# A binary-weight convolution kernel: five taps of the first nine blocks summed on TensorE, sums brought out by ScalarE, statistics scaled in one step

**Profiler page.** The page is one execution under the profiler, slowest core; times in us unless marked ns, Lnnn a source line. Parts: engine busy times, 40 slices in busy tenths (PEclk is TensorE's granted clock), DMA queues, the critical chain, the costliest instruction groups (busy, mean ns, idle before and its releaser), DMA issues.

```text
span 2091.2 us, 32905 instructions
## 1 busy us (share of the span) xinstructions
PE 1979.9 (95%) x10732; PEld 958.1 (46%) x10732; DVE 1847.9 (88%) x2140; ACT 1234.9 (59%) x2113; POOL 1660.4 (79%) x789
## 2 busy tenths in 40 slices
PE   4778999999999999999999999999999999999999
PEld 1333444444444444444444444444444444444455
DVE  6788989899998989989889998989989898999866
ACT  5656566575656657565665756657565665755431
POOL 4666888888888888888888887888878888888861
PEclk9889999999999999999999999999999999999999
DMA  4100201102020020202002020110202002000011
GB/s 176 59 3 9 89 27 48 68 27 90 28 89 18 28 90 27 89 27 89 29 27 89 27 90 28 53 63 27 90 27 89 18 28 89 27 27 27 33 39 54
DMA packets 36161, 108.07 MB, mean 52 GB/s; under 512 B 2960, under 2 KB 30704, under 8 KB 31984
## 3 DMA queue, kind: packets, MB, share of 16 engines
q1 hardware_dynamic: 35952, 105.55, 13.1%
HBM read 54.16 MB, written 51.38 MB: 50 GB/s over the span
## 4 chain that ended last, share of the span: by engine, by line
PE 71%; DVE 13%; ACT 7%; issue 6%; POOL 2%; DMA 0%; SPq 0%; ACTq 0%; DVEq 0%; POOLq 0%
PE PS L995 54%; PE PS L961 5%; ACT JUNK_X L471 4%; DVE PROD L714 4%; PE PS L976 4%; PE PS L950 3%; PE PS L1098 3%; POOL X L442 2%; DVE WZ L749 1%; DVE HL L757 1%; PE PS L1020 1%; ACT PS L540 1%; DVE PROD L716 1%; DVE PS L729 1%; DVE PROD L735 1%
## 5 line engine op out<-in xcount | busy, mean ns | idle before, releaser
L995 PE MATMUL PS<-HL,CW 128*128 128x456 f16 (+1 forms) x7560 | 1551.2, 354 | 18.2 <-DVE HL L757 15.0
L442 POOL TENSOR_TENSOR X<-X,PROD 128x912 f32<-128x912 f32 x618 | 1311.6, 2122 | 105.8 <-POOL X L442 49.6
L995 PEld LDWEIGHTS PS<-HL,CW 128*128 128x128 f16 x7560 | 710.1, 97 | 741.1 <-issue 96.0
L529 ACT ACTIVATE WH<-PS,B,MASK 96x456 f16<-96x456 f32 x336 | 243.8, 726 | 342.6 <-PE PS L961 340.6
L471 ACT ACTIVATE JUNK_X<-X 128x784 f16<-128x784 f32 (+1 forms) x464 | 410.9, 888 | 10.5 <-POOL X L442 10.5
L714 DVE TENSOR_TENSOR PROD<-PS,XN 128x2736 f32<-128x2736 f32 x112 | 336.4, 3004 | 46.5 <-PE PS L976 38.1
L442 POOL TENSOR_TENSOR X<-PROD 128x912 f32<-128x912 f32 x103 | 219.2, 2128 | 182.7 <-DVE PROD L714 182.7
L721 DVE TENSOR_TENSOR PROD<-PS,XN 128x1824 f32<-128x1824 f32 x112 | 230.1, 2055 | 76.1 <-PE PS L976 48.4
L518 ACT ACTIVATE T<-PS,BNF 64x228 f16<-64x228 f32 x224 | 120.2, 536 | 285.6 <-PE PS L950 282.7
L749 DVE SCALAR_TENSOR_TENSOR WZ<-PS,B,WH 96x456 f16<-96x456 f32 x336 | 228.4, 680 | 22.5 <-ACT WH L529 22.0
L716 DVE TENSOR_TENSOR PROD<-PS,XN 128x1824 f32<-128x1824 f32 x112 | 229.5, 2049 | 4.6 <-PE PS L976 4.6
(11 more groups left out here) (79 smaller groups left out, 1038.9 us busy)
## 6 DMA issues: line engine op xcount, KB each, us to landing
out_dram<-X SPq DMA_DIRECT2D x111, 448.0 KB, 2.9
X<-x_dram SPq DMA_DIRECT2D x30, 1568.0 KB, 9.9
X<-x_dram SPq DMA_DIRECT2D x4, 784.0 KB, 6.5
X<-conv_w_dram SPq DMA_DIRECT2D x1, 2304.0 KB, 11.6
out_dram<-X SPq DMA_DIRECT2D x2, 224.0 KB, 2.1
X<-w2t_dram SPq DMA_DIRECT2D x1, 144.0 KB, 7.3
SEL<-sel_dram SPq DMA_DIRECT2D x1, 72.0 KB, 6.7
GAVG<-group_avg_dram SPq DMA_DIRECT2D x1, 64.0 KB, 8.1
```

The costliest lines, as they stand in the source:

```text
L442: pool.tensor_tensor(acc, PROD[:, 0, :, :] if i == 1 else acc, PROD[:, k, :, :], ALU.add).then_inc(added, 2 if i == 1 else 1)
L529: act.activation(WH[:, buf, :], PS[0:TPT * WROWS, WTILE, 0:WIDE], ACT.Identity, bias=B2[:, 2, i:i + 1], scale=MASK[:, :]).then_inc(high_re ...
L995: ins = pe.matmul(PS[:, CONV + o, rows], CW[:, t, k, P * o:P * (o + 1)], HL[:, h, t, tap_of(b, k)][:, rows], start=first, stop=last)
```

**Starting point.**

| | before |
|---|---|
| median of 3 runs | 2093.98 us (2092.93 to 2097.34) |
| profiled execution, its own time | 2093.03 us |
| its span in the trace | 2091.2 us |
| PE busy | 1979.9 us (95%) |
| DVE busy | 1847.9 us (88%) |
| POOL busy | 1660.4 us (79%) |
| ACT busy | 1234.9 us (59%) |
| granted TensorE clock, 0 to 45 us | 1.00 |
| granted TensorE clock, 60 to 75 us | 0.77 |
| granted TensorE clock, 125 to 150 us | 0.81 |
| granted TensorE clock, 200 to 250 us | 1.00 |
| PE busy in 125 to 150 us | 17.54 us |
| PE busy in 200 to 225 us | 25.00 us |
| one-element statistics step L680, mean of 2 in 30 to 176 us | 0.214 us |

**Task.**

```python
# x: (16, 256, 56, 56) float32
def layer0(x):                      # x is already normalised
    t = relu(bn(einsum('bchw,oc->bohw', x, w1)))            # 64 channels
    weight = einsum('bchw,oc->bohw', t, w2) + b2            # 16 groups x 9 taps
    patches = the 9 shifted copies of zero-padded x
    return (weight * patches).sum(over the 9 taps)
def layer1(x):
    scale = mean(abs(w), axis=(1, 2, 3))
    return conv3x3(x, scale * sign(w))
x = x + layer0(gn(x))
x = x + layer1(gn(x))
```

**Patch.**

- Early blocks: TensorE sums taps 0 to 4 (two matmuls each, of two fp32 passes). Taps 0 and 1 come at the first position, taps 2, 3 and 4 at the second; before, two at each.
- ScalarE writes that sum plus the mean to `X1` (`early_sum`), and GpSimd adds taps 5, 6, 7, 8 to it, in that order; the vector engine's `final_term` is left out in these blocks.
- Six dummy matmuls run on TensorE from the first piece of x on, four more after the first group average; their result isn't used.
- `scale_and_bias` multiplies the factor (`XSCALE` or `XCONV`) into the scale at once and writes `NORM_UP` directly; the two-element scaling at its end is gone, for every image.

```diff
--- before.py
+++ after.py
@@ -132,7 +132,6 @@
         SD = sb("SD", [P, 2])
         RS0 = sb("RS0", [P, 2])
         TMP = sb("TMP", [P, 2])
-        NORM = sb("NORM", [P, 2, 2, 2])
         NORM_UP = sb("NORM_UP", [P, 2, 2, 2])
         BACK = sb("BACK", [P, 2, 2])
         CSW = sb("CSW", [P, 3, KT])
@@ -200,8 +199,8 @@
         LAST = spare[:, KT * TAPS * KT * P + P:KT * TAPS * KT * P + P + KT * WIDE].rearrange("p (t s) -> p t s", t=KT)
         W2D = spare[:, KT * TAPS * KT * P + P + KT * WIDE:][:, 0:TAPS * WROWS]
         W2F = spare[:, KT * TAPS * KT * P + P + KT * WIDE + TAPS * WROWS:][:, 0:TAPS * WROWS]
-        TENSOR_TAPS = (0, 2, 4, 6)
-        POOL_TAPS = (1, 3, 5, 7)
+        TENSOR_TAPS = (0, 1, 2, 3, 4)
+        POOL_TAPS = (5, 6, 7, 8)
         EARLY = NB + CONV_LAG
         PRODUCED = (3, 3, 3, 5, 6, 5, 8, 8, 9)
@@ -391,18 +390,13 @@
             def sum_block_early(g, acc):
-                terms = [PROD[:, k, :, :] for k in POOL_TAPS]
-                if g > 0:
-                    pool.wait_ge(added, g * SUMS)
-                pool.wait_ge(prod_done, g * TAPS + PRODUCED[POOL_TAPS[1]])
-                pool.tensor_tensor(acc, terms[0], terms[1], ALU.add).then_inc(added, 2)
-                for i in range(2, len(terms)):
-                    pool.wait_ge(added, g * SUMS + i)
-                    pool.wait_ge(prod_done, g * TAPS + PRODUCED[POOL_TAPS[i]])
-                    pool.tensor_tensor(acc, acc, terms[i], ALU.add).then_inc(added, 1)
-                pool.wait_ge(added, g * SUMS + len(terms))
                 pool.wait_ge(last_ready, g + 1)
-                pool.tensor_tensor(acc, acc, LAST, ALU.add).then_inc(added, SUMS - len(terms))
+                for i, k in enumerate(POOL_TAPS):
+                    if g + i > 0:
+                        pool.wait_ge(added, g * SUMS + i)
+                    pool.wait_ge(prod_done, g * TAPS + PRODUCED[k])
+                    pool.tensor_tensor(acc, acc, PROD[:, k, :, :] if k < SUMS else LAST, ALU.add
+                                       ).then_inc(added, 1 if i + 1 < len(POOL_TAPS) else SUMS - i)
             def sum_abs(i):
@@ -554,6 +548,14 @@
                 act.activation(CW[:, :, :, :].rearrange("p t k o -> p (t k o)")[:, part], WRAW[:, part], ACT.Sign
                                ).then_inc(signs_ready, 1)
                 act.activation(WRAW[:, part], WRAW[:, part], ACT.Abs).then_inc(abs_ready, 1)
+
+            def early_sum(g, parity, j):
+
+                if (g, j) == (NB, 0):
+                    act.wait_ge(abs_summed, 1)
+                act.wait_ge(tensor_added, (g + 1) * len(TENSOR_TAPS))
+                act.activation(X1[:, parity, :, wide_of(j)], EARLY_SUM, ACT.Identity, bias=BACK[:, parity, 1:2], scale=1.0
+                               ).then_inc(last_ready, 1)
             def root(kind, n):
                 act.wait_ge(chain[kind], n * STEPS + 6)
@@ -612,6 +614,8 @@
                         split(im.n - 1, 1 - im.parity, 1, 1)
                     if j == 0 and im.before:
                         root(1, im.n - 1)
+                    if im.here and early(im.n * NB + j):
+                        early_sum(im.n * NB + j, im.parity, j)
                     if isinstance(im.n, int) and im.n == 0 and j < SIGN_PARTS:
                         signs(j)
@@ -671,28 +675,29 @@
                 s = n * STEPS
                 one = slice(kind, kind + 1)
-                scale, bias = NORM[:, kind, parity, 0:1], NORM[:, kind, parity, 1:2]
+                scale, bias = NORM_UP[:, kind, parity, 0:1], NORM_UP[:, kind, parity, 1:2]
+                up = XCONV if kind else XSCALE
                 dve.wait_ge(sd_ready[kind], n + 1)
                 link(dve.reciprocal(RS0[:, one], SD[:, one]), kind, s + 7)
                 link(dve.tensor_scalar(TMP[:, one], RS0[:, one], RS0[:, one], VAR[:, one], ALU.mult, ALU.mult), kind, s + 8)
                 link(dve.tensor_scalar(MSQ[:, one], TMP[:, one], -0.5, 1.5, ALU.mult, ALU.add), kind, s + 9)
-                link(dve.tensor_scalar(scale, RS0[:, one], MSQ[:, one], None, ALU.mult), kind, s + 10)
-                link(dve.tensor_scalar(bias, GRP[:, kind, 0:1], scale, -1.0, ALU.mult, ALU.mult), kind, s + 11)
+                link(dve.tensor_scalar(scale, RS0[:, one], MSQ[:, one], up, ALU.mult, ALU.mult), kind, s + 10)
                 if kind == 0:
-                    dve.tensor_scalar(BACK[:, parity, 0:1], VAR[:, one], scale, 1.0 / XSCALE, ALU.mult, ALU.mult)
+                    dve.tensor_scalar(BACK[:, parity, 0:1], VAR[:, one], scale, 1.0 / (XSCALE * up), ALU.mult, ALU.mult)
                     dve.tensor_copy(BACK[:, parity, 1:2], GRP[:, kind, 0:1])
-                dve.tensor_scalar(NORM_UP[:, kind, parity, :], NORM[:, kind, parity, :], XCONV if kind else XSCALE,
-                                  None, ALU.mult).then_inc(chain[kind], 1)
+                dve.tensor_scalar(bias, GRP[:, kind, 0:1], scale, -1.0, ALU.mult, ALU.mult).then_inc(chain[kind], 2)
             def slots_free(g, row):
                 taps = range(TPT * row, min(TPT * row + TPT, SUMS))
                 if early(g) or (isinstance(g, int) and g == EARLY):
                     if g > 0:
-                        dve.wait_ge(tensor_added, (g - 1) * len(TENSOR_TAPS)
-                                    + max(TENSOR_TAPS.index(k) + 1 for k in taps if k in TENSOR_TAPS))
-                        dve.wait_ge(added, (g - 1) * SUMS + max(2, *(POOL_TAPS.index(k) + 1 for k in taps if k in POOL_TAPS)))
+                        if row < 2:
+                            dve.wait_ge(tensor_added, (g - 1) * len(TENSOR_TAPS)
+                                        + max(TENSOR_TAPS.index(k) + 1 for k in taps if k in TENSOR_TAPS))
+                        if row > 0:
+                            dve.wait_ge(added, (g - 1) * SUMS + max(POOL_TAPS.index(k) + 1 for k in taps if k in POOL_TAPS))
                 elif later(g - 1):
                     dve.wait_ge(added, (g - 1) * SUMS + TPT * row + len(taps))
@@ -868,9 +873,6 @@
                         low_half(n - 1, 1, 1)
                     if j == 0 and im.before:
                         group_variance(1, n - 1)
-                    if im.here and early(g):
-                        dve.wait_ge(tensor_added, (g + 1) * len(TENSOR_TAPS))
-                        final_term(g, parity, LAST, EARLY_SUM)
                     if j == 4 and im.after:
                         scale_and_bias(0, n + 1, 1 - parity)
@@ -1021,8 +1023,16 @@
                                         start=k == TENSOR_TAPS[0], stop=k == TENSOR_TAPS[-1])
                     ins.then_inc(tensor_added, 1)
+            def keep_clock(count):
+
+                for _ in range(count):
+                    pe.matmul(PS[:, BCAST, 0:BLK], X[:, 0, 0, 0:P], X[:, 0, 0, 0:BLK], start=True, stop=True)
+
+            pe.wait_ge(first_loaded[0], 16)
+            keep_clock(6)
             pe.wait_ge(consts_loaded, 16 * CONSTS)
             group_average(0, 0)
+            keep_clock(4)
             pe.wait_ge(chain[0], 3)
             hidden(0, 0)
             pe.wait_ge(consts_ready, SETUP)
@@ -1059,7 +1069,7 @@
                     if nxt:
                         weight_tile(next_g, 0, next_buf)
                     if im.here and early(g):
-                        add_products(g, 0, 2)
+                        add_products(g, 0, 1)
                     if j == 4 and im.after:
                         pe.wait_ge(t_ready, g + 2)
                         group_average(0, n + 1)
@@ -1077,7 +1087,7 @@
                     if nxt:
                         weight_tile(next_g, 1, next_buf)
                     if im.here and early(g):
-                        add_products(g, 4, 6)
+                        add_products(g, 2, 3, 4)
                     if c:
                         convolve(c[0], c[2], 58, 72)
                     if isinstance(n, int) and (n, j) == (0, NB - 1):
```

**Effect.** Run time stayed within half a per cent, down by 0.46%.

| | before | after |
|---|---|---|
| median | 2096.27 us (9 runs) | 2086.39 us (9 runs) |
| range | 2089.92 to 2098.20 us | 2082.15 to 2089.79 us |
| ratio of the two, 95% interval | 1 | 0.9954 (0.9941 to 0.9968) |
| profiled execution, its own time | 2093.03 us | 2088.59 us |
| its span | 2091.2 us | 2086.8 us |

The kernel is about 10 us faster, and the table shows two opposite terms: at the start of the convolution the changed kernel is 9.7 us late, and the convolution stage itself then takes 2018.5 - 188.4 = 1830.1 us instead of 1844.3 us, 14.2 us less.

A forecast was written before the change was run, and what follows sets the result against it. The prediction took TensorE to bound the kernel, busy nearly throughout from 200 us on, with only its short waits to be won. It summed 2094 - 20 - 4 - 1 = 2069 us, range 2052 to 2088.

The forecast's parts named there:

- The steady state: Image boundary: folding the two-element scaling takes about 1.1 us off the vector engine's order; two thirds of 30 us waits, 20 us.
- The early blocks: First nine blocks, 16.3 us each: moving the sums to three taps at the second position gains 0.4 us per block, 4 us.
- ScalarE's signs and the wait for the sum: First nine blocks: work and waiting said to count against the gain there; no size of their own given.
- The third tap at the second position: First nine blocks: about 2.4 us added on TensorE before the next broadcast, but these taps no longer wait for row 2.
- its final addition: First nine blocks: the vector engine's last addition, 1.2 us, which the change removes; counted as a gain.
- The low clock at the first position: First nine blocks: eight fp32 passes from 115.58 us ran 0.76 us apart, against 0.39 us later; vector engine idle 3.1 us.
- The start: Before the first products: the dummy matmuls and the shorter first chain give 1 us.
- The rival named in the forecast: First nine blocks grow 4 us each at low clock, steady waits move to the next producer: 2120 us; slower given 0.08.

**Why the prediction was right in its sign and wrong in its size.**

The kernel became about 10 us faster because a step that had waited for GpSimd no longer does, worth about 21 us, while four late GpSimd additions in the early blocks cost about 14. The statistics alone, with nothing else changed, took the kernel to 0.9898 of its time (2073.91 us, 21.4 us less by that ratio, 20.0 by the medians); the new sums of the early blocks alone made it 14.2 us slower (2108.41 us). The forecast had the first at 20 us, and the second as a gain of 4 us.

**The steady state, forecast 20 us, measured 21.4 us.** The cause was named rightly. The last step of the statistics chain, on two elements per partition, took 1070 ns in the median, against 214 ns for the one-element step before it. In 29 of 32 cases it began inside a GpSimd addition and ended within 0.03 us of that addition's end; the three that met none took 0.16 to 0.17 us. Done as two one-element steps, with an instruction more, it took 150 and 144 ns, and the kernel 2079.63 us, 15.9 us less. The Trainium skill says the same in "SBUF — State Buffer", section "Who interferes with whom": a vector instruction in a two-port mode, which `tensor_scalar` can enter, and a GpSimd instruction exclude each other for the whole instruction. The trace agrees: the step waited for the rest of additions of 2.12 us, 29 times out of 29.

The way from there to 20 us was partly luck. The forecast added two waits of TensorE, 15.0 us for WZ (a spread weight tile that the vector engine finishes) and 15.0 us for HL (the convolution's normalised input), called both that same delay, and took two thirds. With the delay gone the first wait vanished and the second stayed at 15.0 us in 13 times. The two stood in series: within one image the vector engine's chain ran 1.15 us earlier behind the products (the activations T start 421.08 - 416.91 = 4.17 us after them instead of 411.52 - 406.20 = 5.32), so HL came earlier by as much, but TensorE, no longer held up 1.06 us before, came to HL earlier by as much too. One delay gives back one shift per image, 14 of about 1.1 us, not the sum of the waits behind it.

The rest of the 21.4 us, some 5 us, stands in no wait of the profile. Part of it is how often TensorE's clock fell to its lower level in the convolution stage, which differs between executions: 13.1 us in all in the kernel before, 10.2 with the statistics alone, 17.1 with two one-element steps. With half of that time taken off as lost, an estimate, the stage is 1837.8 and 1840.4 us long in the two profiles with the two-element step (the kernel before, and the new early sums alone), and 1819.3 to 1821.6 us in four with one-element steps. By that the step is worth about 18 us, 15 of them the vanished wait; some 3 us stay open.

**The early blocks, forecast 4 us gained, measured 14.2 us lost.** This is the step that failed: "ScalarE's signs and the wait for the sum push the other way. I put the balance at 0.4 us gained per block, 4 us in all." These are the new sums of the first nine blocks: the forecast counted TensorE's and the vector engine's work inside a block and did not follow GpSimd. Before, three of GpSimd's four additions ran while TensorE was still summing, and one (2.1 us) waited for the sum. After, ScalarE writes the sum into the accumulator first, and all four (8.6 us) come behind it. Inside the first image that tail is hidden. At its end it isn't: ScalarE's sums over the last block waited 6.0 us for GpSimd, TensorE 4.9 us for what follows from them, and the eighth block took 22.9 us instead of 15.6 (15.6 to 17.2 in three profiles with the old sums). The tail also ran into the tenth and eleventh block. With the same additions made ahead of ScalarE's copy, so that one stands behind it, the eighth block took 17.4 us, and the whole kernel 0.9909 of the time before (2076.33 us): this order alone is worth 9.4 us by the ratios, 7.7 by the medians.

The balance inside the other blocks was wrong by less: 17.2 us each on the average of the first seven instead of 16.5, a loss of 0.7 us where 0.4 us of gain was forecast (16.9 us with the new sums alone). The third tap at the second position was put at 2.4 us more on TensorE, although the four passes it adds took 1.69 us in the row that the forecast read; in the two blocks compared, twelve passes took 4.75 us where eight had taken 1.69 and 1.80, so 1.3 us more. The vector engine lost its final addition (1.2 us), but then waits for TensorE's twelve passes, 1.1 to 2.2 us in six of the seven blocks, and some 0.6 us for ScalarE, which now works behind the sum. The low clock at the first position, eight passes in 5.1 us, most of them 0.76 us apart (1.2 GHz), was as before, which the forecast had. With TensorE kept at work in its idle stretches the clock granted there was 1.00 instead of 0.80, the passes took 3.2 us, and three blocks fell to 14.8, 16.0 and 15.7 us: so the low level of the clock costs about 1.7 us in a block.

**The start, forecast 1 us, 1.7 us in the profile.** The first products began at 26.27 us instead of 27.96. The eight matmuls of the first hidden layer took 0.99 us after the dummies instead of 1.79, and the chain of statistics ended 0.5 us earlier. The gain is not steady: in two other kernels with the same dummies at the start the first products began at 26.95 and 28.41 us, and in the four profiles without them at 27.70 to 28.39 us, so the 1 us is neither confirmed nor refuted.

The rival named in the forecast, fp32 passes at the low clock throughout with 4 us more per block, did not occur: the twelve passes at the second position ran at the higher level of the clock (2.4 GHz), 0.38 us apart, except in the eighth block, where they came after TensorE's idle 4.9 us and took 7.2 us.

**What to carry to other kernels.**

Where the vector engine has a tiny step on two elements beside a busy GpSimd, look at its duration: one element at a time, or a factor folded into an earlier step, can be worth a microsecond per occurrence. Waits that one delay causes on an engine stand in series and are not to be added: ask by how much the last of them moves. When a sum changes its order of additions, follow the engine that adds to the end of the stage, since additions that come behind a late term are hidden in the middle and paid for at the boundary. Before a difference of a few us between two profiles is put down to the source, compare how long the clock stood at its lower level in each.

**What the runs showed of the hardware that was not expected.**

- A two-element step of 0.16 us took up to 1.21 us beside GpSimd's additions, while one-element steps in the same place took 0.14 to 0.22 us in all 32 cases. The Trainium skill, "VectorE: DVE Perf Modes", section "Mode 2×_2P — use both read ports for one tensor", gives an outermost dimension, of those longer than one, that is even, or odd and equal for source and destination, as a condition of that mode. A step on one element has no dimension longer than one, and the one-element steps of this trace did not behave as if they were in that mode.
- The view of the granted clock gives 1.00 where the trace has no record of it: in the kernel before the first record lies at 38 us, and the page has 1.00 up to 45 us, while the eight matmuls of 228 columns at 18.46 us took 1.79 us, against 0.99 us in stretches granted 1.00 later on.
- Thirty-two further dummy instructions on TensorE, outside the loop, went with a convolution stage 20 us longer in the profiled execution: 10.8 us of it are five waits of up to 2.3 us that nothing in the profile released, one at each turn of the loop, and an estimated 8.5 us are TensorE's lower clock, which it was granted for 34.1 us instead of 17.1. The cause of the waits is open.
- In the convolution stage, where TensorE is busy nearly throughout, the granted clock still fell to 0.50 in every kernel, for 10.2 to 34.1 us in all. Inside the loop it fell at the end of TensorE's wait of 1.15 us for HL, and only at a few of the 13 such waits; in the kernel with further dummies it fell during two of the waits at the loop's turns as well.
